# Copying a group's attention outputs out of the accumulator in two halves, with a wait of its own for each half

## The chip, the core and the metric

One Trainium2 chip; the kernel runs on one of its cores. The core has a matrix engine (PE), a vector engine (DVE), a scalar engine (ACT), a general engine (POOL), and SP, which here only issues DMAs. Each runs its own instructions in order, and they wait for each other by semaphores. The metric is the device time of one launch in microseconds (us).

## The reference

One transformer layer on x of shape (2, 1024, 256) with a context of (2, 154, 256), cut to what matters:

```
n  = layernorm(x)
kv = concat(ctx, n) @ Wkv;  q = n @ Wq            # 16 heads of 16
a  = softmax(q k^T / 4, masked where key j > query i + 154)
x  = x + (a v) @ Wout + bout
x  = x + moe_ffn(layernorm(x))                     # 8 experts, top-k by expert, gelu
```

## The kernel before

The program has three stretches: projections and layer norm (0 to 66 us), attention (66 to 236 us), and after it the output projection, the routing of tokens to experts and the expert FFN (236 to 372 us). The change is in attention.

**Groups and steps.** Attention runs over 8 groups: 2 batches by 4 groups of 4 heads (`g0` = 0 to 7, `LAST` = 7). A group has all 1024 queries and the 10 tiles of 128 keys. The key tiles are spread over six steps (`STEPS`): tile 0; 5 and 6; 4 and 7; 3, 8 and 9; 1; 2. In a step each of the 4 heads `r` has one score tile of at most 1024 columns in PSUM, of which there are three to go round (`st_ps`, six banks). For every group, step and head:

- PE makes the scores (`scores`, L1097: a matmul for each 32 keys and each stretch of columns);
- ACT takes the exponential of the whole tile in one instruction (`exps`, L863), from PSUM into `pbuf`;
- DVE puts zeros in the masked triangle of steps 1 to 5 (`masks`, L1637);
- PE multiplies with the values and adds up in `o_ps`, the last two banks of PSUM (`values`, L1121): bank 6 holds queries 0 to 511, bank 7 queries 512 to 1023. `half` 0 of a step does pieces of the upper queries, `half` 1 the rest (`VALUE_PIECES`). In steps 0, 4 and 5 this is exactly the upper bank, then the lower one.

**The order on PE is written out** (`group`, L1167 to L1172). In step s stand the scores of heads 0, 1 and 2, the upper half of the *previous* step's values, the scores of head 3, and the lower half of the previous step's values. So the values of a group's last step stand in step 0 of the next group, and the first values of the next group stand in its step 1.

**The end of a group.** When both halves of the last step are in (`pv_done`), DVE copies the whole of `o_ps`, 1024 columns, to `raw` in SBUF (`take_outputs`, L1647) and increments `raw_done`. Three things wait for that: the first values of the next group (L1111), which start the accumulator anew; the DMA of the row sums (`sums_away`, L596); and through it the DMAs that pack the outputs. SP's queue goes on with the queries and keys of the group after next (L557). Group 7 is copied by ACT instead, in two halves (`take_raw`, L877), the upper one on the semaphore `pv_upper`. Group 0 has no group ahead of it, and its first values don't wait for a copy (`if g0`, L1110).

Of the kernel before, what the change touches and what calls it, by code (L numbers as in the profile page):

```python
# [16 lines left out]
S = 1024  # L17
# [5 lines left out]
NG = 4  # L23
# [35 lines left out]
def first_query(t):  # L59
    return max(0, t * P - M)  # L60
# [11 lines left out]
NSTEP = len(STEPS)  # L72
# [14 lines left out]
def split_at_bank(c0, c1):  # L87

    out = []
    while c0 < c1:  # L90
        c = min(c1, (c0 // 512 + 1) * 512)
        out.append((c0, c))
        c0 = c
    return out


def halves(pieces):

    cut = min(range(1, len(pieces)), key=lambda i: abs(sum(p[2] - p[1] for p in pieces[:i]) - sum(p[2] - p[1] for p in pieces[i:])))
    return pieces[:cut], pieces[cut:]  # L100
# [2 lines left out]

VALUE_PIECES = [halves(sorted(((t, a, z, c0 - q0) for (t, q0, c0) in step for (a, z) in split_at_bank(q0, S)),
                              key=lambda p: -p[1])) for step in STEPS]

LAST = NB * NG - 1
# [3 lines left out]
def xattn_ffn(nc, x, ctx, Wq, Wkv, Wout, bout, Wg, W1, W2, out, rows_d, qd, kd, sums_d, recs_d, force_shift=False):  # L113
# [13 lines left out]
    with es:  # L127
# [3 lines left out]
        def sem(name):  # L131
            return es.enter_context(nc.semaphore(name))
# [29 lines left out]
        raw = mid[:, NB * KT * S:NB * KT * S + S]  # L162
# [75 lines left out]
        o_ps = ps[:, 1024 * NST:1024 * NST + 1024]  # L238
# [50 lines left out]
        pv_done = sem("pv_done")  # L289
        w1_in = sem("w1_in")  # L290
        w2_in = sem("w2_in")
        raw_done = sem("raw_done")
        packed = sem("packed")
        sums_out = sem("sums_out")
# [5 lines left out]
        pv_upper = sem("pv_upper")  # L300
# [495 lines left out]
        def _(act):  # L796
# [72 lines left out]
            def take_raw(n, half):  # L869

                if n == 0:
                    act.wait_ge(pv_upper, 1)
                    act.wait_ge(sums_out, 16 * LAST)
                    act.wait_ge(packed, 16 * GH * LAST)
                else:
                    act.wait_ge(pv_done, 2 * NG * NSTEP + 2)
                nc.scalar.copy(raw[:, 512 * half:512 * half + 512], o_ps[:, 512 * half:512 * half + 512]).then_inc(last_raw, 1)  # L877
# [7 lines left out]
            def normal(t):  # L885

                nc.scalar.activation((xn2a if t < QT else xn2b)[:, t % QT, :], xres[:, t, :], ACT.Identity,
                                     bias=shift2[:, t:t + 1], scale=rstd[:, t:t + 1]).then_inc(xn2s_done, 1)

            take_raw(0, 1)  # L890
            take_raw(1, 0)
            nc.scalar.activation(warm[:, 1:2], ones_b[0:1, 0:1], ACT.Sqrt)
            take_back(0, 1)
# [73 lines left out]
        def _(pe):  # L967
# [5 lines left out]
            def free_bank(jn):  # L973

                if jn in VJ:
                    pe.wait_ge(vcopy_done, VJ.index(jn) + 1)
                elif jn in TR:
                    pe.wait_ge(tr_done, TR.index(jn) + 1)
                elif jn in QK:
                    pe.wait_ge(lo_done, QK.index(jn) + 1)  # L980
                elif JOBS[jn][0] == "s":
                    pe.wait_ge(wgc_done, 1)
                elif JOBS[jn][0] == "w":
                    pe.wait_ge(woT_done, 1)
                elif JOBS[jn][0] == "g":
                    pe.wait_ge(extra_done, 2)
                elif JOBS[jn][0] == "l":
                    pe.wait_ge(lxT_done, JOBS[jn][1] + 1)
                elif JOBS[jn][0] == "m":
                    pe.wait_ge(lx_done, JOBS[jn][1] + 1)  # L990
                elif JOBS[jn][0] == "n":
                    pe.wait_ge(over_done, JOBS[jn][1] + 1)
                else:
                    pe.wait_ge(flag_done, JOBS[jn][1] + 1)
# [108 lines left out]
            def values(pa, s, g0, half):  # L1103


                pieces = VALUE_PIECES[s][half]
                if s == 0:
                    for jn in range(len(JOBS) - 2, len(JOBS)):
                        free_bank(jn)
                    if g0:  # L1110
                        pe.wait_ge(raw_done, g0)  # L1111
                    pe.wait_ge(v_in, g0 + 1)
                    pe.wait_ge(exp_done, (g0 * NSTEP + s) * GH + GH + NST)
                elif s == NSTEP - 1 and half == 0:
                    assert all(a >= first_query(t) + P for (t, a, z, dc) in pieces)
                    pe.wait_ge(exp_done, (g0 * NSTEP + s) * GH + GH + NST)
                else:
                    pe.wait_ge(mask_done, g0 * ((NSTEP - 1) * GH) + s * GH)
                for (t, a, z, dc) in pieces:
                    for r in range(GH):  # L1120
                        last = nc.tensor.matmul(o_ps[32 * r:32 * r + 32, a:z], v_st[pa][:, t, r, :],  # L1121
                                                pbuf[:, s % 2, r, a + dc:z + dc],
                                                start=(t == 0), stop=(t == STEP_TILES[-1][-1]), skip_group_check=True)
                if half == 1:
                    last.then_inc(pv_done, 1)
                elif g0 == LAST and s == NSTEP - 1:
                    last.then_inc(pv_upper, 1)

            def maxima(pa, g0):
# [26 lines left out]
            def values_before(half, pa, s, g0, before_g):  # L1156
                if s > 0:
                    values(pa, s - 1, g0, half)
                elif before_g is not None:
                    values(1 - pa, NSTEP - 1, before_g, half)  # L1160
# [30 lines left out]
            for half in range(2):  # L1191
                values(1, NSTEP - 1, 2 * NG - 1, half)
# [148 lines left out]
        def _(v):  # L1341
# [298 lines left out]
            def take_outputs(g0):  # L1640

                v.wait_ge(biased, TT // 2)
                v.wait_ge(pv_done, g0 * NSTEP + NSTEP + 2)
                if g0:
                    v.wait_ge(sums_out, 16 * g0)
                    v.wait_ge(packed, 16 * GH * g0)
                nc.vector.tensor_copy(raw, o_ps).then_inc(raw_done, 1)  # L1647

            def group(pa, g0, fl, before_g=None):
                with v.If(fl > 0):  # L1650
                    take_maxima(pa, g0)
                if before_g is not None:
                    take_outputs(before_g)
                masks(g0)
# [280 lines left out]
```

## Time and profile before

| | before |
|---|---|
| median of 3 runs | 374.89 us (374.08 to 375.56) |
| the profiled execution's own time | 374.39 us |
| its span, first to last instruction | 372.3 us |
| busy over the span: PE, ACT, DVE, POOL | 350.2, 265.4, 209.0, 117.1 us |
| mean granted PE clock | 0.977 of full speed |
| scores on PE, L1097 | 101.4 us in 2048 matmuls |
| values on PE, L1121 | 96.8 us in 1024 matmuls |
| exponentials on ACT, L863 | 168.6 us in 192 instructions |
| copies out of the accumulator on DVE, L1647 | 8.6 us in 7 instructions |

The profile is one execution; the 2.1 us between its time and its span lie outside the first and last instruction. "Idle before" is the time an engine stood still just ahead of a group's instructions, with what ended it. PE is the matmuls, PEld the loading of their weights, which overlaps them. Durations of consecutive ACT and PE instructions overlap in the trace, so how fast such an engine goes is read from the distance of two starts, not from a duration.

### The profile page before, as it was taken

The numbers are of one execution on the slowest core, as the hardware profiler recorded it, in microseconds if no ns is written. First come the engines' busy times: TensorE is split into PE (matmuls) and PEld (weight loads), VectorE is DVE, ScalarE is ACT, GpSimd is POOL, SyncE is SP. The second block draws the span as 40 slices with busy tenths as digits, with TensorE's granted clock in tenths as the row PEclk, the third lists the DMA queues.
The fourth block names the chain that finished last, engine by engine and source line by source line (L and its number), as shares of the span: only waits on it lengthen the run. The fifth ranks groups of instructions, "written<-read, shape, count | busy, mean of one in ns | idle before, by whom it ended". The sixth has DMA issues, their size and how long they took to land.

```text
span 372.3 us, 10987 instructions
## 1 busy us (share of the span) xinstructions
PE 350.2 (94%) x4336; PEld 227.7 (61%) x4336; DVE 209.0 (56%) x724; ACT 265.4 (71%) x385; POOL 117.1 (31%) x178
## 2 busy tenths in 40 slices
PE   8999999899999999999999999995858899999993
PEld 7757547353545444453535444584747899999992
DVE  4999788453636546463545546598788232323231
ACT  2675564999999999999999999515861545454530
POOL 5445677000000303012030303602422655555422
PEclk9999999999999999999999999999696999999998
DMA  7724798600548535562549513700660422322200
GB/s 251 192 91 130 241 251 295 209 11 3 143 122 260 126 101 138 166 162 66 126 129 267 130 38 87 243 0 2 229 225 11 139 87 73 98 81 85 61 24 31
DMA packets 37325, 47.68 MB, mean 128 GB/s; under 512 B 8764, under 2 KB 26610, under 8 KB 37265
## 3 DMA queue, kind: packets, MB, share of 16 engines
q1 hardware_dynamic: 34368, 40.26, 37.0%
q0 software_dynamic: 2560, 6.30, 5.6%
q8 instruction: 38, 0.62, 0.7%
q10 hardware_dynamic: 337, 0.32, 0.3%
q14 instruction: 22, 0.18, 0.2%
HBM read 32.71 MB, written 13.81 MB: 125 GB/s over the span
## 4 chain that ended last, share of the span: by engine, by line
PE 79%; ACT 9%; DVE 7%; issue 2%; POOL 2%; POOLq 0%
PE ps L1121 19%; PE ps L1097 18%; PE ps L1302 10%; PE ps L1314 9%; PE ps L1082 8%; ACT pbuf L863 8%; PE ps L1034 5%; PE ps L1004 2%; PE ps L1235 2%; DVE stats L1671 1%; DVE xe L1666 1%; PE ps L1291 1%; PE ps L1183 1%; POOL pbuf L759 1%; PE ps L1018 1%
## 5 line engine op out<-in xcount | busy, mean ns | idle before, releaser
L863 ACT ACTIVATE pbuf<-ps 128x1024 f32<-128x1024 f32 (+3 forms) x192 | 168.6, 1035 | 0.4 <-PE ps L1097 0.4
L1637 DVE SCALAR_TENSOR_TENSOR pbuf<-pbuf,seen 128x128 f32<-128x128 f32 (+2 forms) x288 | 74.0, 294 | 64.2 <-ACT pbuf L863 63.5
L1097 PE MATMUL ps<-q_st,k_st 98*32 98x512 bf16 (+4 forms) x2048 | 101.4, 318 | 2.8 <-ACT pbuf L863 2.6
L1121 PE MATMUL ps<-pbuf,v_st 128*32 128x512 f32 (+4 forms) x1024 | 96.8, 473 | 0.1
L1097 PEld LDWEIGHTS ps<-q_st,k_st 98*32 98x32 bf16 x2048 | 51.8, 96 | 68.3 <-issue 25.6
L729 POOL TENSOR_TENSOR mid<-mid 64x256 f32<-64x256 f32 x28 | 20.2, 751 | 74.7 <-DVE pbuf L1637 63.4
L1121 PEld LDWEIGHTS ps<-pbuf,v_st 128*32 128x32 f32 x1024 | 27.2, 109 | 24.7 <-issue 11.8
L1302 PEld LDWEIGHTS ps<-mid,piece_f 128*128 128x128 f32 x320 | 38.7, 192 | 1.6 <-issue 0.7
L1302 PE MATMUL ps<-mid,piece_f 128*128 128x128 f32 x320 | 39.0, 275 | 0.5 <-issue 0.5
L1314 PE MATMUL ps<-pbuf,mid 128*128 128x256 f32 x160 | 37.7, 379 | 0.0
L945 ACT ACTIVATE mid<-ps 128x512 f32<-128x512 f32 x20 | 11.9, 597 | 34.4 <-PE ps L1302 34.3
L1879 DVE SCALAR_TENSOR_TENSOR mid<-ps,slot_gate,mid 128x256 f32<-128x256 f32 x20 | 9.7, 484 | 46.9 <-PE ps L1314 46.9
L767 POOL DMA_INDIRECT mid<-token_rows,slot_tok x20 | 22.2, 1111 | 36.8 <-DVE mid L1879 21.5
L1082 PE MATMUL ps<-mid,pbuf 128*128 128x512 f32 (+1 forms) x80 | 32.3, 540 | 0.0
L1314 PEld LDWEIGHTS ps<-pbuf,mid 128*128 128x128 f32 x160 | 28.9, 190 | 3.1
L701 POOL COPY v_st<-wts 128x640 f32<-128x640 f32 x8 | 6.2, 779 | 71.0 <-PE ps L1121 71.0
L776 POOL DMA_INDIRECT out<-mid,slot_tok x20 | 20.1, 1007 | 17.2 <-DVE mid L1879 12.2
L935 ACT COPY piece_f<-wts 128x1024 f32 x20 | 20.9, 1046 | 4.5 <-DVE more L1857 4.0
L1235 PE MATMUL ps<-same_e,ones_b 128*128 128x128 bf16 x251 | 21.6, 251 | 0.0
L715 POOL TENSOR_TENSOR wts<-pbuf,wts 128x512 bf16<-128x512 f32 (+1 forms) x20 | 20.8, 1039 | 1.6
L840 ACT CAST wts<-ps 128x512 bf16<-128x512 f32 (+1 forms) x20 | 10.4, 524 | 15.1 <-PE ps L1082 15.1
L1082 PEld LDWEIGHTS ps<-mid,pbuf 128*128 128x128 f32 x80 | 13.6, 189 | 11.3 <-issue 10.5
(253 smaller groups left out, 382.6 us busy)
## 6 DMA issues: line engine op xcount, KB each, us to landing
wts<-in_L_ffn_W SPq DMA_DIRECT2D x16, 512.0 KB, 5.1
k_st<-k_cut SPq DMA_DIRECT2D x48, 147.2 KB, 2.9
q_st<-q_cut SPq DMA_DIRECT2D x48, 128.0 KB, 2.9
q_cut<-wts SPq DMA_DIRECT2D x8, 384.0 KB, 3.6
k_cut<-wts SPq DMA_DIRECT2D x8, 384.0 KB, 3.7
token_rows<-xe SPq DMA_DIRECT2D x4, 512.0 KB, 4.2
mid<-mid SPq DMA_DIRECT2D x28, 64.0 KB, 2.5
mid<-reciprocals SPq DMA_DIRECT2D x28, 64.0 KB, 2.3
```

What stands on the lines that cost most here:

```text
L715: nc.gpsimd.tensor_tensor(piece[:, i % NPIECES, 2, 0:w], rem[:, i % NREM, 0:w], piece[:, i % NPIECES, 1, 0:w], ALU.subtract).then_inc(low_ ...
L729: last = nc.gpsimd.tensor_tensor(mine, mine, den[at:at + GH * HD, n0:n0 + S // SCALE_CUTS], ALU.mult)
L767: pool.indirect_dma_start(xs_sb[k % XRING], None, rows_d[:, :], bass.IndirectOffsetOnAxis(slot_tok[:, k:k + 1], 0), bounds_check=T - 1, oo ...
L863: nc.scalar.activation(pbuf[:, s % 2, r, c0:c1], st_ps[(s * GH + r) % NST][:, c0:c1], ACT.Exp, scale=SCALE).then_inc(exp_done, 1)
L935: nc.scalar.copy(w1c_sb[k % 2], w1_sb[:, bass.ds(e * (KT * F), KT * F)]).then_inc(fw_done, 1)
L1082: last = nc.tensor.matmul(bk[:, 0:w], w_ap, xcT[:, b, k, c0:c0 + w], start=(k == 0), stop=(k == KT - 1))
L1097: last = nc.tensor.matmul(st_ps[(s * GH + r) % NST][c:c + 32, a:z], k_st[pa][:, r, t * P + c:t * P + c + 32], q_st[pa][:, r, q0 + a - c0:q ...
L1121: last = nc.tensor.matmul(o_ps[32 * r:32 * r + 32, a:z], v_st[pa][:, t, r, :], pbuf[:, s % 2, r, a + dc:z + dc], start=(t == 0), stop=(t = ...
L1235: nc.tensor.matmul(bank(4)[:, 0:P], ones_b[:, :], same_e[:, :], start=True, stop=True)
L1302: last = nc.tensor.matmul(bank(2 + k % 2)[:, c * P:(c + 1) * P], w1c_sb[k % 2][:, kk * F + c * P:kk * F + (c + 1) * P], xT_sb[k % 2][:, kk ...
L1314: last = nc.tensor.matmul(bank(6 + k % 2)[:, 0:D], hT_sb[k % 2][:, kk * P:(kk + 1) * P], w2c_sb[k % 2][:, kk * D:(kk + 1) * D], start=(kk ...
L1637: last = nc.vector.scalar_tensor_tensor(a, a, 3.0e38, seen[:, off:off + w], ALU.min, ALU.mult)
```

## The change

The last values matmul of the upper half now increments `pv_upper` in every group, not only in group 7. DVE's one copy becomes two: the upper 512 columns on `pv_upper`, the lower 512 on `pv_done`. The first increments a new semaphore, `raw_upper`, the second the old `raw_done`. The next group's first values wait for `raw_upper` before their upper half and for `raw_done` before their lower half. ACT's copy in group 7 waits for the same matmul as before, by a count of 8. The DMAs still wait for `raw_done`.

```diff
@@ exit copies of group 7 (ACT)
                 if n == 0:
-                    act.wait_ge(pv_upper, 1)
+                    act.wait_ge(pv_upper, 2 * NG)
@@ values (PE)
                     if g0:
-                        pe.wait_ge(raw_done, g0)
+                        pe.wait_ge(raw_done if half else raw_upper, g0)
...
                 if half == 1:
                     last.then_inc(pv_done, 1)
-                elif g0 == LAST and s == NSTEP - 1:
+                elif s == NSTEP - 1:
                     last.then_inc(pv_upper, 1)
@@ take_outputs (DVE)
                 v.wait_ge(biased, TT // 2)
-                v.wait_ge(pv_done, g0 * NSTEP + NSTEP + 2)
+                v.wait_ge(pv_upper, g0 + 1)
                 if g0:
                     v.wait_ge(sums_out, 16 * g0)
                     v.wait_ge(packed, 16 * GH * g0)
-                nc.vector.tensor_copy(raw, o_ps).then_inc(raw_done, 1)
+                nc.vector.tensor_copy(raw[:, 512:], o_ps[:, 512:]).then_inc(raw_upper, 1)
+                v.wait_ge(pv_done, g0 * NSTEP + NSTEP + 2)
+                nc.vector.tensor_copy(raw[:, 0:512], o_ps[:, 0:512]).then_inc(raw_done, 1)
```

On DVE, between two groups (`mid` is the memory that holds `raw`), there stood before:

```order
L1647 COPY mid<-ps 128x1024 [waits sums_out,packed,pv_done,biased]
L1637 SCALAR_TENSOR_TENSOR pbuf<-pbuf,seen 128x128 [waits exp_done]
L1637 SCALAR_TENSOR_TENSOR pbuf<-pbuf,seen 128x128
L1637 SCALAR_TENSOR_TENSOR pbuf<-pbuf,seen 128x128 [waits exp_done]
L1637 SCALAR_TENSOR_TENSOR pbuf<-pbuf,seen 128x128
```

and now (the changed file has its lines shifted by 3 to 5) stands:

```order
L1650 COPY mid<-ps 128x512 [waits sums_out,packed,pv_upper,biased]
L1652 COPY mid<-ps 128x512 [waits pv_done]
L1640 SCALAR_TENSOR_TENSOR pbuf<-pbuf,seen 128x128 [waits exp_done]
L1640 SCALAR_TENSOR_TENSOR pbuf<-pbuf,seen 128x128
```

One instruction became two in the same place; the masks of the next group's step 1 still follow behind.

On PE, in step 1 of a group from 1 on, the scores of head 2, the upper values of step 0, the scores of head 3 and the lower values of step 0 stood before as:

```order
L1097 MATMUL ps<-q_st,k_st 32x410 x4
L1121 MATMUL ps<-pbuf,v_st 32x512 [waits v_in,raw_done,exp_done,flag_done,vcopy_done]
L1121 MATMUL ps<-pbuf,v_st 32x512 x3
L1097 MATMUL ps<-q_st,k_st 32x512 [waits exp_done]
L1097 MATMUL ps<-q_st,k_st 32x512 x3
L1097 MATMUL ps<-q_st,k_st 32x26 x4
L1097 MATMUL ps<-q_st,k_st 32x410 x4
L1121 MATMUL ps<-pbuf,v_st 32x512 [waits v_in,raw_done,exp_done,flag_done,vcopy_done]
```

and stand now as:

```order
L1100 MATMUL ps<-q_st,k_st 32x410 x4
L1124 MATMUL ps<-pbuf,v_st 32x512 [waits v_in,raw_upper,exp_done,flag_done,vcopy_done]
L1124 MATMUL ps<-pbuf,v_st 32x512 x3
L1100 MATMUL ps<-q_st,k_st 32x512 [waits exp_done]
L1100 MATMUL ps<-q_st,k_st 32x512 x3
L1100 MATMUL ps<-q_st,k_st 32x26 x4
L1100 MATMUL ps<-q_st,k_st 32x410 x4
L1124 MATMUL ps<-pbuf,v_st 32x512 [waits v_in,raw_done,exp_done,flag_done,vcopy_done]
```

No matmul moved; one of five semaphores of the first wait is another.

## Rows read from the trace of the kernel before

**Rows 1.** Busy us of PE, PEld, DVE, ACT, POOL; PEclk, DMA; two stretches

```profile
66.60:236.00 169.40, 166.77 (x3056) 76.59 (x3052) 87.07 (x316) 168.64 (x192) 24.57 (x34) 1.00 0.47 131
236.00:372.30 136.30, 118.44 (x954) 107.41 (x946) 67.06 (x256) 61.89 (x122) 54.34 (x80) 0.94 0.27 86
```

**Rows 2.** Group of ACT by line, whole span: busy us, mean ns, idle before

```profile
L863 ACT ACTIVATE pbuf<-ps 128x1024 f32<-128x1024 f32 (+3 forms) x192 | 168.6, 1035 | 0.4 <-PE ps L1097 0.4
```

**Rows 3.** The chain that ended last, 66 to 245 us: start us, us, what

```profile
66.64 1.77 ACT pbuf L863 x2
...
87.63 3.78 ACT pbuf L863 x4
...
214.10 3.78 ACT pbuf L863 x4
```

**Rows 4.** Timeline of ACT, group 0: start us, us, engine, line, tiles, count

```profile
72.80 1.03 ACT L863 ACTIVATE pbuf<-ps 128x948 f32<-128x948 f32 x1
...
73.66 1.01 ACT L863 ACTIVATE pbuf<-ps 128x948 f32<-128x948 f32 x1
...
76.20 1.91 ACT L863 ACTIVATE pbuf<-ps 128x948 f32<-128x948 f32 x2
...
77.11 1.01 ACT L863 ACTIVATE pbuf<-ps 128x974 f32<-128x974 f32 x1
...
86.66 1.07 ACT L863 ACTIVATE pbuf<-ps 128x922 f32<-128x922 f32 x1
```

**Rows 5.** Timeline of ACT in group 1, at the same four places

```profile
93.78 1.03 ACT L863 ACTIVATE pbuf<-ps 128x948 f32<-128x948 f32 x1
...
94.80 0.96 ACT L863 ACTIVATE pbuf<-ps 128x948 f32<-128x948 f32 x1
...
97.34 0.98 ACT L863 ACTIVATE pbuf<-ps 128x948 f32<-128x948 f32 x1
...
98.18 1.01 ACT L863 ACTIVATE pbuf<-ps 128x974 f32<-128x974 f32 x1
```

**Rows 6.** Timeline of PE in group 0, 69 to 76 us

```profile
70.46 0.60 PE L1097 MATMUL ps<-q_st,k_st 98*32 98x512 bf16 x12 [0.32 <-ACT pbuf L863]
...
70.89 1.03 PE L1121 MATMUL ps<-pbuf,v_st 128*32 128x512 f32 x8
...
73.03 1.43 PE L1097 MATMUL ps<-q_st,k_st 98*32 98x512 bf16 x36
```

**Rows 7.** Timeline of all engines in group 1, 91 to 95.5 us

```profile
90.57 1.23 DVE L1647 COPY mid<-ps 128x1024 f32<-128x1024 f32 x1 [2.52 <-PE ps L1121]
...
91.45 0.60 PE L1097 MATMUL ps<-q_st,k_st 98*32 98x512 bf16 x12 [0.19 <-ACT pbuf L863]
91.89 0.64 SPq L597 DMA_DIRECT2D sums<-mid  x1
91.98 0.19 PEld L1121 LDWEIGHTS ps<-pbuf,v_st 128*32 128x32 f32 x8 [0.19 <-issue]
92.01 1.07 PE L1121 MATMUL ps<-pbuf,v_st 128*32 128x512 f32 x8
...
92.28 0.49 DVE L1637 SCALAR_TENSOR_TENSOR pbuf<-pbuf,seen 128x128 f32<-128x128 f32 x2 [0.49 <-ACT pbuf L863]
...
93.28 1.07 PE L1121 MATMUL ps<-pbuf,v_st 128*32 128x512 f32 x8
...
94.14 1.42 PE L1097 MATMUL ps<-q_st,k_st 98*32 98x512 bf16 x36
```

**Rows 8.** Timeline of PE, 88 to 90.6 us

```profile
88.27 1.03 PE L1121 MATMUL ps<-pbuf,v_st 128*32 128x512 f32 x8
...
89.56 0.86 PE L1121 MATMUL ps<-pbuf,v_st 128*32 128x410 f32 x8
```

**Rows 9.** Lines L1647 and L1666 of DVE: ns min/median/max, first and last start

```profile
L1647 DVE COPY mid<-ps x7: 1224/1225/1225, 90.6 to 217.0; 128x1024 f32<-128x1024 f32 x7
...
L1666 DVE TENSOR_TENSOR xe<-xe,ps x16: 400/422/430, 235.8 to 252.8; 128x264 f32<-128x264 f32 x16
```

More of the change, by code:

```diff
@@ L105 @@
                               key=lambda p: -p[1])) for step in STEPS]
+for _first, _second in (VALUE_PIECES[0], VALUE_PIECES[-1]):
+    assert all(p[1] >= S // 2 for p in _first) and all(p[2] <= S // 2 for p in _second)
 LAST = NB * NG - 1
@@ L291, in xattn_ffn @@
         w2_in = sem("w2_in")
+        raw_upper = sem("raw_upper")
         raw_done = sem("raw_done")
```

## The prediction

> **What bounds the kernel now.** I read the busy times by stretch first. From 66.6 to 236 us, attention, ACT is busy 168.64 of 169.40 us, and PE 166.77 at full clock [rows 1]. The table of groups says the same of ACT: 192 exponentials, 168.6 us, and only 0.4 us idle before them, once [rows 2]. So ACT sets the pace, and a PE wait is worth only what it takes from ACT. But "idle 0.4" is too coarse for this change. The durations of ACT overlap (1.03 us each, started every 0.84 to 0.91), and a late start of some tenths hides in that overlap. The reader must look at the distance of two starts.
>
> The chain of waits gives the period of a group: the first exponential of group 0 starts at 66.64, that of group 1 at 87.63, that of group 7 at 214.10 [rows 3]. Group 0 therefore takes 20.99 us, and groups 1 to 6 take (214.10 - 87.63) / 6 = 21.08 on average. Group 0 is the one that has no copy to wait for. It is a control inside the trace: 0.09 us is what the other groups pay, with whatever else differs.
>
> Where it is paid shows in ACT's starts. Between the last exponential of step 1 and the first of step 2, 0.86 us pass in group 0 (72.80 to 73.66) [rows 4] and 1.02 in group 1 (93.78 to 94.80) [rows 5]. A 948-column exponential takes 0.84 when nothing is late (97.34 to 98.18) [rows 5]. So group 1 has a stall of 0.18 us there and group 0 one of 0.02.
>
> PE shows why. In group 0 the scores of head 2 start at 70.46 and the upper values at 70.89, 0.43 us later [rows 6]. In group 1 it is 91.45 and 92.01, 0.56 us later, with the copy running from 90.57 to 91.80 and the weights loaded at 91.98 [rows 7]. From there PE runs without a gap through the lower values (93.28) to the scores of step 2 (94.14), for which ACT waits until 94.80 [rows 7].
>
> **The change part by part, against the profiled 374.39 us** (span 372.3 and 2.1 around it; the median of the runs shown, 374.89, is 0.5 higher).
>
> *The upper copy.* The previous group's upper values start at 88.27 and end at 89.30 [rows 8]. The old copy starts 0.15 us after its last matmul ended (89.56 + 0.86 = 90.42, copy at 90.57) [rows 7, 8], so the new one starts near 89.45. The trace has no copy of 512 columns. Between 264 columns in 422 ns and 1024 in 1225 [rows 9] a column costs 1.06 ns, which makes 0.68 us for 512; the bounds are those two rows, 0.42 and 1.23. It ends at 90.13 (at the upper bound 90.68), at least 1.2 us before the values want to start. DVE stands idle there: 2.52 us before the old copy [rows 7].
>
> *The lower copy.* It starts at 90.57, as the whole one did, and ends at 91.25 instead of 91.80. The lower values come at 93.28 [rows 7], 2 us later, so their wait costs nothing. Behind it on DVE stand the next masks, which wait for ACT until 92.28 [rows 7]. SP's DMA of the sums and all that follows in its queue start 0.55 us earlier, and nobody waits for them on the chain. I set the copies at 0. Without this cover the split would cost 2 x 0.68 - 1.23 = 0.14 us a group, 1.0 us in all.
>
> The Trainium skill has a rule against such splits: "VectorE: DVE Perf Modes", in its section on the errata, says that a fixed cost is paid per instruction, measured there at about 150 cycles of 0.96 GHz. By it two copies cost 0.16 us a group more than one, 1.1 us in 7 groups, if they lay on the path; the trace shows them beside an idle DVE, so the sum would stay as it is.
>
> *The first values.* With `raw_upper` long there, PE goes from the scores of head 2 to the upper values in 0.43 us, as in group 0 [rows 6], so at 91.88 instead of 92.01: 0.13 us earlier. The bounds are 0 (what holds PE is the handling of five semaphores instead of group 0's four, which the change doesn't lessen) and 0.18 (the whole stall). I take 0.13. The scores of step 2 then start at 94.01, ACT's exponential 0.66 later as now at 94.67, and ACT itself is ready at 93.78 + 0.84 = 94.62. The stall shrinks from 0.18 to some 0.03; group 0, at 0.02, agrees. That is 0.16 us gained.
>
> *What is late next.* Group 0 doesn't keep it all. From step 2 to step 3 its starts lie 0.91 apart (76.20 to 77.11) [rows 4], in group 1 0.84 (97.34 to 98.18) [rows 5]. PE is only just fast enough in these steps, and an ACT that comes earlier finds it late by 0.07 there. Net: 0.16 - 0.07 = 0.09 us a group, the same as the difference of the periods.
>
> *The added increment.* `pv_upper` is now counted up in seven more groups. Scores and lower values end with one already, and PE goes on 0.86 us after the lower values' start (93.28 to 94.14) [rows 7], so it costs nothing.
>
> *Sum.* 7 x 0.09 = 0.6 us. Routing and FFN (the 136.30 us behind 236 [rows 1]) begin earlier by that and don't change. 374.39 - 0.6 = 373.8 for an execution like the profiled one; from the median of the runs 374.89 - 0.6 = 374.3, my forecast. It is 0.16%, under the 0.5% (1.9 us) that a measurement of this kernel can tell from no change.
>
> **Rivals.**
>
> *All of the step 2 stall goes.* Group 0 enters attention cold, and its 0.07 at step 3 could be its own. Then 7 x 0.16 = 1.1 us, 373.8. For it: group 0 has extra work around it, its DMAs still in flight. Against: after step 2 a steady group has the same program as group 0.
>
> *Nothing goes.* The weights come 0.18 us after the copy's end [rows 7], and part of it may be semaphore handling that stays. Or ACT is late for a reason other than this wait. Then 374.9. Against it stands the difference of the periods.
>
> *More than 0.5% faster.* The first exponential of a group is late too: 0.97 us after the one before it (86.66 to 87.63) [rows 3, 4], which has 922 columns, where one of 948 takes 0.84. If PE's lead lasted to the end of the group, this stall of 0.13 went as well: 7 x (0.16 + 0.13) = 2.0 us, 372.9. Against: that stall follows group 0 as well, which had no copy to wait for.
>
> *Slower, by contention in the accumulator.* Until now DVE never read `o_ps` while PE wrote it. Now the upper copy (0.68 us) runs while PE adds up the lower bank. If PE stood still for that time, the scores behind it would be late for ACT by up to 0.68 us a group: 7 x 0.68 = 4.8 us, 379.7. It shows as slower than 0.5% from 0.27 us a group on. Against: the old copy reads PSUM beside scores that PE writes into other banks, and beside ACT's reads, and ACT loses nothing. From a group's first start to the last one of step 1, ACT takes 6.16 us in group 0, without a copy (66.64 to 72.80), and 6.15 in group 1, with one (87.63 to 93.78) [rows 3 to 5].
>
> "PSUM — Partial Sum Buffer" of the Trainium skill, in its section on bank collisions, says that different engines on different banks run clean, and that the hardware doesn't stall on a collision but reports an error. By it this rival has no mechanism and the sum stays; the trace of before has no row of a read of `o_ps` under PE's writes.
>
> **How the numbers follow.** The forecast has 0.54, the whole stall 0.21, nothing 0.18, the 2.0 us 0.04, the contention 0.03. The first three lie within 0.5%: 0.93. Faster has 0.04, slower 0.03. The runs of before spread from 374.08 to 375.56. The lowest with 1.1 us off gives 373.0, the highest with nothing off 375.6; that is the range, and it leaves out the two outer cases.
>
> **What would show it.** In the profile after: ACT's start of step 2 in groups 1 to 7 some 0.86 us behind the one before it, not 1.02; the start of step 3 0.91 behind, not 0.84; a period of 20.99 in groups 1 to 6; PE's upper values 0.43 after the scores of head 2; copies of about 0.68 us, the lower one at the place of the old one. A first interval still at 1.02 shows the "nothing" case; lower values of a group's last step that take longer than 0.86 us beside the copy show contention. I am wrong if the periods stay at 21.08, or if the time moves by more than 1.9 us.

## The result and the profile after

The changed kernel took 373.54 us (median of 7 runs, 372.65 to 374.23), the kernel before 374.52 us (7 runs, 374.08 to 375.56). The ratio on record is 0.9967, with a 95% interval of 0.9952 to 0.9982; it isn't the plain quotient of the two medians, which is 0.9974. Two more measurements of 12 runs each gave 0.9986 (0.9966 to 1.0006) and 0.9978 (0.9965 to 0.9992). The forecast was 374.3 us, in a range of 373.0 to 375.6 and within 0.5% of no change, and it held. The median lies 0.8 us below it. Half of that comes from the starting point, for the kernel before stood at 374.89 us by three runs and stands at 374.52 by seven; the other half is a gain of 1.0 us in these medians against 0.6 forecast. Whether the gain is 0.6 us or more is taken up with e2 and e9.

The profiled execution took 373.54 us, its span is 371.5 us. By stretch (us, busy time and count of PE, PEld, DVE, ACT, POOL, granted clock, DMA) it answers to [rows 1]:

```profile
66.00:236.00 170.00, 167.38 (x3068) 74.49 (x3060) 88.44 (x323) 168.44 (x193) 24.60 (x34) 1.00 0.48 133
236.00:371.50 135.50, 118.55 (x942) 108.41 (x938) 66.89 (x255) 61.45 (x122) 54.16 (x80) 0.93 0.26 83
```

ACT is still busy without a break as long as there are exponentials: each of the 192 starts before the one ahead of it ends, and the last ends at 233.99. The chain of waits gives the first exponential of groups 0, 1 and 7:

```profile
65.99 1.77 ACT pbuf L866 x2
...
86.98 3.78 ACT pbuf L866 x4
...
212.90 3.78 ACT pbuf L866 x4
```

Against [rows 3]: group 0 takes 20.99 us as before, and groups 1 to 6 take (212.90 - 86.98) / 6 = 20.99 instead of 21.08. Every later group now runs like the one without a copy ahead of it. The whole of attention starts 0.65 us earlier too. Most of that is there by 6 us: DVE, which waits for the second pair of x tiles, goes on at 5.31 us instead of 5.79. It is chance: the kernel before, profiled again, starts attention at 66.06 and 65.92.

The timeline of all engines in group 1, from the upper copy to the scores of step 2, answers to [rows 7, 8] (start us, us, engine, line, tiles, count, idle before):

```profile
88.80 0.69 DVE L1650 COPY mid<-ps 128x512 f32<-128x512 f32 x1 [1.39 <-PE ps L1124]
...
88.91 0.86 PE L1124 MATMUL ps<-pbuf,v_st 128*32 128x410 f32 x8
...
89.85 0.69 DVE L1652 COPY mid<-ps 128x512 f32<-128x512 f32 x1 [0.36 <-PE ps L1124]
...
90.64 0.64 SPq L600 DMA_DIRECT2D sums<-mid  x1
90.80 0.60 PE L1100 MATMUL ps<-q_st,k_st 98*32 98x512 bf16 x12 [0.19 <-ACT pbuf L866]
91.06 0.29 PEld L1124 LDWEIGHTS ps<-pbuf,v_st 128*32 128x32 f32 x8
91.23 1.03 PE L1124 MATMUL ps<-pbuf,v_st 128*32 128x512 f32 x8
...
91.63 0.49 DVE L1640 SCALAR_TENSOR_TENSOR pbuf<-pbuf,seen 128x128 f32<-128x128 f32 x2 [1.09 <-ACT pbuf L866]
...
92.51 1.03 PE L1124 MATMUL ps<-pbuf,v_st 128*32 128x512 f32 x8
...
93.37 1.43 PE L1100 MATMUL ps<-q_st,k_st 98*32 98x512 bf16 x36
```

The upper copy runs from 88.80 to 89.49, beside PE's values into the lower bank, which take 0.86 us as they did without it. The lower copy follows at 89.85 and ends at 90.54, 1.97 us before the lower values. Counted from the group's first exponential it ends 3.56 us in, where the old copy ended 4.17 us in: 0.61 us earlier, 0.55 were forecast. PE goes from the scores of head 2 (90.80) to the upper values (91.23) in 0.43 us, and the weights, which came only 0.18 us behind the old copy's end, load beside the scores (91.06). The masks wait for ACT and not for the copies (91.63). Over the 7 groups the two halves measure (ns min/median/max, first and last start):

```profile
L1650 DVE COPY mid<-ps x7: 691/691/692, 88.8 to 214.7; 128x512 f32<-128x512 f32 x7
...
L1652 DVE COPY mid<-ps x7: 690/692/692, 89.9 to 215.8; 128x512 f32<-128x512 f32 x7
```

### The profile page after: what moved, and what is told of

Same layout as the page of the kernel before. It is cut to its first block, busy times and chain, and to the rows that moved or that the text cites. A ratio compares the mean times of both kernels' runs of the same rounds, so it can differ in the third digit from the quotient of the medians.

```text
span 371.5 us, 10994 instructions
## 1 busy us (share of the span) xinstructions
PE 350.3 (94%) x4336; PEld 226.0 (61%) x4336; DVE 210.2 (57%) x731; ACT 264.8 (71%) x385; POOL 117.0 (31%) x178
## 4 chain that ended last, share of the span: by engine, by line
PE 80%; ACT 9%; DVE 6%; issue 2%; POOL 2%; POOLq 0%
PE ps L1124 19%; PE ps L1100 18%; PE ps L1305 10%; PE ps L1317 9%; PE ps L1085 8%; ACT pbuf L866 8%; PE ps L1037 5%; PE ps L1238 3%; PE ps L1007 1%; DVE stats L1676 1%; DVE xe L1671 1%; PE ps L1294 1%; PE ps L1186 1%; POOL pbuf L762 1%; PE ps L1021 1%
## 5 line engine op out<-in xcount | busy, mean ns | idle before, releaser
L1100 PEld LDWEIGHTS ps<-q_st,k_st 98*32 98x32 bf16 x2048 | 49.6, 96 | 70.3 <-issue 27.1
L1238 PE MATMUL ps<-same_e,ones_b 128*128 128x128 bf16 x251 | 22.6, 258 | 0.0
```

The lines of the kernel that those rows point to most:

```text
L1100: last = nc.tensor.matmul(st_ps[(s * GH + r) % NST][c:c + 32, a:z], k_st[pa][:, r, t * P + c:t * P + c + 32], q_st[pa][:, r, q0 + a - c0:q ...
L1238: nc.tensor.matmul(bank(4)[:, 0:P], ones_b[:, :], same_e[:, :], start=True, stop=True)
```

## The experiments

The first exponentials of groups 1 and 7 stand in every profile's chain of waits; a sixth of their distance is the period of a group, in which chance outside attention has no part. "Gap" is the time from the start of head 2's scores to the start of the first upper values in step 1. The ratios are those on record for the runs; they differ from the quotients of the medians by up to 0.002.

| run | groups 1 and 7 start | period us | gap us | ratio to before (95% interval) |
|---|---|---|---|---|
| before | 87.63, 214.10 | 21.08 | 0.56 | |
| the changed kernel | 86.98, 212.90 | 20.99 | 0.43 | 0.9967 (0.9952 to 0.9982) |
| e1, before itself | 87.05, 213.79 | 21.12 | | 0.9996 (0.9979 to 1.0013) |
| e2, changed again | 88.53, 214.45 | 20.99 | | 0.9986 (0.9966 to 1.0006) |
| e3, both copies waited for | 87.07, 213.01 | 20.99 | 0.43 | 0.9984 (0.9967 to 1.0000) |
| e4, lower copy first | 87.40, 214.49 | 21.18 | 0.65 | 1.0018 (1.0000 to 1.0035) |
| e5, a third copy ahead | 88.17, 219.56 | 21.90 | 1.37 | 1.0138 (1.0116 to 1.0160) |
| e6, ACT copies the upper half | 87.32, 216.19 | 21.48 | | 1.0057 (1.0036 to 1.0078) |
| e7, changed, masks turned | 87.57, 213.58 | 21.00 | | 0.9971 (0.9955 to 0.9986) |
| e8, before, masks turned | 87.79, 214.20 | 21.07 | | 0.9991 (0.9975 to 1.0008) |
| e9, changed a third time | 87.71, 213.63 | 20.99 | | 0.9978 (0.9965 to 0.9992) |
| e10, before itself again | 86.91, 213.35 | 21.07 | | 0.9991 (0.9976 to 1.0006) |

### e1, e2, e9, e10: how large is the gain?

e1 and e10 are the kernel before, e2 and e9 the changed one, unedited. For e1:

> The kernel before, unchanged, timed against itself. It gives the spread of a ratio without a cause, and a second profile. Every theory: ratio 1.000, period of groups 1 to 6 21.08 us, step 2's first exponential 1.02 us behind the one before it. In the profiles so far attention began 0.65 us earlier in the changed kernel, because the first inputs landed earlier; if that is chance, this run's start of attention lies anywhere between 65.9 and 66.7 us.

For e2:

> The changed kernel again. Theory A (the trace's account: 7 groups by 0.09 us and nothing else): ratio 0.9984, 0.6 us. Theory B (the change also moves something outside attention, worth another 0.4 to 0.6 us): ratio 0.997, and the profile shows the stretch after attention, or the one before it, shorter than the unchanged kernel's profiles do. Period 20.99 in both.

For e9:

> The changed kernel a third time, since its two ratios so far, 0.9967 and 0.9986, leave open whether it gains the 0.6 us that its periods show or twice that. Theory A (0.6 us): ratio 0.9984. Theory B (1.2 us): 0.9968. The period of groups 1 to 6 is 20.99 us in both; under B some other stretch must be shorter by 0.6 us than in both profiles of the kernel before.

For e10:

> The kernel before against itself once more, as the ruler for the run beside it. Both theories: 1.000, period 21.07 to 21.08 us. The distance of this ratio from 1 is what a ratio of that run can be off without a cause.

The period separates the kernels each time: 20.99 in all three profiles of the changed one; 21.08, 21.12 and 21.07 in those of before (the 21.12 has one group of 21.35, the others 21.06 to 21.12). The ratios don't: the changed kernel has 0.9967, 0.9986 and 0.9978, mean 0.9977, and the unchanged one against itself 0.9996 and 0.9991, mean 0.9994. Between the two means lie 0.0017, 0.6 us. Beside each other on one chip the medians are 374.31 and 374.42 (e2, e1), and 373.84 and 374.47 (e9, e10): 0.1 and 0.6 us apart. The 0.6 us of the periods agree with that. The second theory wanted another stretch to be shorter. None is. Attention starts at 65.92 to 66.64 us in the three profiles of before and at 65.92 to 66.72 in those of the changed kernel, and from the end of the last exponential to the end of the span the kernel before takes 137.0 to 137.1 us, the changed one 137.2 to 137.5. The times alone don't exclude a further 0.5 us.

Much of what sets e2 apart is the granted clock. Five of its 12 executions have a mean clock of 0.965 or 0.969, one of e9's 12 has, and none of the first seven of the changed kernel. Without the executions under 0.97, picked after the fact, the medians are 373.48 and 374.31 (e2, e1), and 373.76 and 374.40 (e9, e10): 0.8 and 0.6 us apart. More on this clock stands in the last section.

### e3: is it the wait for their own half?

```diff
-                        pe.wait_ge(raw_done if half else raw_upper, g0)
+                        pe.wait_ge(raw_done, g0)
```

> Two copies, but the next group's first values wait for both, in both halves. Theory C (what counts is that the last copy ends at some 0.55 us earlier; a wait for their own half adds nothing): the lower copy is over 0.6 us before the values can start, so the period is 20.99 and the ratio that of the changed kernel. Theory D (the wait for their own half is what brings the gain): the period is back near 21.08 and the ratio 1.000.

The chain of waits of e3, groups 1 and 7:

```profile
87.07 3.78 ACT pbuf L866 x4
...
213.01 3.78 ACT pbuf L866 x4
```

The period is (213.01 - 87.07) / 6 = 20.99, the changed kernel's to the hundredth, and the gap is 0.43 us. Theory C holds: the wait for their own half brings nothing here. What helps is that half the copy is done before the last values are in, so that the last copy ends 0.69 us behind its start instead of 1.23. It ends 0.52 to 0.55 us before the upper values' weights load, early enough for both halves.

### e4 and e5: what a later copy costs

e4 copies in the other order; the DMAs wait for both.

```diff
-                nc.vector.tensor_copy(raw[:, 512:], o_ps[:, 512:]).then_inc(raw_upper, 1)
                 v.wait_ge(pv_done, g0 * NSTEP + NSTEP + 2)
                 nc.vector.tensor_copy(raw[:, 0:512], o_ps[:, 0:512]).then_inc(raw_done, 1)
+                nc.vector.tensor_copy(raw[:, 512:], o_ps[:, 512:]).then_inc(raw_upper, 1)
```

> The two copies in the other order, both behind the last values: lower, then upper. The upper half is out 0.14 us later than with the whole copy. If the wait for the copy is what makes step 2 late, the first values start 0.57 to 0.70 + 0.0 us behind the scores of head 2 (0.56 before), step 2's first exponential comes 1.16 us behind the one before it, the period is 21.08 + 0.14 = 21.22, and the time is 7 x 0.14 = 1.0 us over before: ratio 1.003. If the five semaphores' handling holds PE, all stays at 0.56, 1.02 and 21.08, ratio 1.000.

The timeline of e4 in group 2, DVE, PE and PEld:

```profile
111.55 0.69 DVE L1652 COPY mid<-ps 128x512 f32<-128x512 f32 x1 [2.54 <-PE ps L1125]
112.16 0.68 DVE L1653 COPY mid<-ps 128x512 f32<-128x512 f32 x1
...
112.40 0.60 PE L1101 MATMUL ps<-q_st,k_st 98*32 98x512 bf16 x12 [0.19 <-ACT pbuf L867]
...
113.02 0.19 PEld L1125 LDWEIGHTS ps<-pbuf,v_st 128*32 128x32 f32 x8 [0.28 <-issue]
113.05 1.06 PE L1125 MATMUL ps<-pbuf,v_st 128*32 128x512 f32 x8
```

The two copies overlap by 0.08 us, so the upper one is out at 112.84, 0.06 us later than one whole copy would be, not 0.14. The weights load at 113.02, and the gap is 0.65 us. The period is 21.18, 0.10 over before; 21.22 and a ratio of 1.003 were expected (1.0018 measured). The overlap takes 0.08 us off the expected 0.14, and the first copy starts 0.18 us behind the end of the last values, where the old one started 0.15 behind. So a split gains nothing by itself, when neither half starts early and the half wanted first is copied last. A split with the upper half first but no earlier start was not run; there the wait for their own half might count.

e5 puts the lower copy a second time between the two. PE's lower values wait for the second of the three, the DMAs for all:

```diff
+                v.wait_ge(raw_done, g0 + 1)
+                nc.vector.tensor_copy(raw[:, 0:512], o_ps[:, 0:512]).then_inc(raw_again, 1)
                 nc.vector.tensor_copy(raw[:, 512:], o_ps[:, 512:]).then_inc(raw_upper, 1)
```

> Lower copy, then the same lower copy once more, then the upper one: the upper values' copy ends two half copies and a wait between them behind the end of the whole copy, some 0.9 us later than before. In e4, 0.14 us of lateness made the interval before step 2's first exponential 1.11 us where it was 1.00 to 1.02. If PE waits for this copy and ACT for PE one to one: first values 1.4 to 1.5 us behind the scores of head 2, that interval 1.84 to 1.95 us, period 20.99 + 0.91 to 1.0 = 21.9 to 22.0 (the 0.07 us at step 3 is hidden), time 5.8 to 6.4 us over before, ratio 1.015 to 1.017. If ACT had slack to make up for it, the period would stay under 21.5 and the ratio under 1.008.

The timeline of e5 in group 2:

```profile
113.89 0.60 PE L1103 MATMUL ps<-q_st,k_st 98*32 98x512 bf16 x12 [0.19 <-ACT pbuf L869]
...
114.37 0.68 DVE L1657 COPY mid<-ps 128x512 f32<-128x512 f32 x1
...
115.23 0.19 PEld L1127 LDWEIGHTS ps<-pbuf,v_st 128*32 128x32 f32 x8 [1.00 <-issue]
115.26 1.06 PE L1127 MATMUL ps<-pbuf,v_st 128*32 128x512 f32 x8 [0.77 <-ACT pbuf L869]
...
116.79 0.96 ACT L869 ACTIVATE pbuf<-ps 128x948 f32<-128x948 f32 x1 [0.39 <-PE ps L1103]
```

The copy ends at 115.05 and the weights load at 115.23, the gap is 1.37 us and the period 21.90. The profile puts PE's 0.77 us down to ACT, but the last exponential that these values need (step 0, head 3) had ended at 113.84; the copy is what came last. In the kernel before (also in e1, e8, e10), in e4 and here the weights load 0.18 us behind the end of the last copy, after 39 of 42 copies, and 0.21 to 0.23 us after the other three. In the changed kernel PE waits for as many semaphores and has group 0's gap of 0.43 us. So it is the copy that holds PE, not the number of semaphores. Set against the changed kernel, the gap grows by 0.13, 0.22 and 0.94 us (before, e4, e5) and the period by 0.09, 0.19 and 0.91. Behind a slack of 0.03 to 0.04 us, PE's lateness reaches ACT one to one.

Two things in e5 came out otherwise than expected. Step 2's first exponential was to start 1.84 to 1.95 us behind the one before it and starts 1.27 behind: the lateness of PE already reaches the last exponential of step 1 (head 3, the row of 116.79), whose scores stand behind the upper values. And the ratio is 1.0138 where 1.015 to 1.017 was expected, though the medians lie 5.9 us apart, inside the expected 5.8 to 6.4.

### e6: work from the idle engine to the busy one

In group g0 ACT copies the upper half of the group before, behind its third exponential; DVE copies the lower half alone.

```diff
+                        if g0 and s == 0 and r == 2:
+                            act.wait_ge(pv_upper, g0)
...
+                            nc.scalar.copy(raw[:, 512:], o_ps[:, 512:]).then_inc(raw_upper, 1)
```

> The changed kernel with the upper half copied by ACT, behind the third exponential of the next group, instead of by DVE. It takes work from an idle engine to the one that sets the pace. 512 columns cost ACT 0.48 us from start to start (1024 cost 0.90, 948 cost 0.84, 0.82 ns a column and 0.06). Theory ACT-bound: period 20.99 + 0.48 - 0.07 = 21.4, 2.9 us over the changed kernel and 2.3 over before, ratio 1.006. Theory PE-bound (ACT has hidden slack): period under 21.1, ratio 0.998 to 1.000.

ACT in group 2 of e6:

```profile
110.62 1.03 ACT L867 ACTIVATE pbuf<-ps 128x1024 f32<-128x1024 f32 x1
...
111.53 0.60 ACT L874 COPY mid<-ps 128x512 f32<-128x512 f32 x1
...
111.99 1.07 ACT L867 ACTIVATE pbuf<-ps 128x1024 f32<-128x1024 f32 x1
```

The copy takes 0.46 to 0.48 us of ACT's time (111.53 to 111.99 by starts, 111.65 to 112.13 by ends), and the period grows by 0.49 over the changed kernel, to 21.48; 21.4 was expected. ACT sets the pace. I had subtracted 0.07 us for a stall at step 3 that would hide some of it. That wasn't there, the first sign that the stall wasn't one.

### e7 and e8: the stall at step 3 that was none

Steps 1 and 2 lay the mask of their second key tile first, and the upper values, which read that tile alone, wait for it alone.

```diff
-                        for (t, q0, c0) in STEPS[s]:
+                        early = s in (1, 2)
+                        for (t, q0, c0) in (STEPS[s][::-1] if early else STEPS[s]):
...
+                            if early and t == STEPS[s][-1][0]:
+                                last.then_inc(mask_first, 1)
@@ values
+                elif s in (1, 2) and half == 0:
+                    pe.wait_ge(mask_first, g0 * 2 * GH + s * GH)
```

e7 has this on top of the change, e8 on top of the kernel before. For e7:

> The changed kernel, and in steps 1 and 2 the mask of the second key tile is laid first, with a semaphore of its own, for which the upper values wait (they read that tile alone). In the changed kernel PE starts the upper values of step 1 at 94.75 behind the second mask, where its scores were done at 94.55. If this is what makes ACT late by 0.07 us at step 3, the interval there is 0.84 and not 0.91, the period 20.92, in all 8 groups 0.6 us less than the changed kernel, ratio 0.997 to before. If step 3 is late for another reason: period 20.99, ratio 0.998 to 0.999.

For e8:

> The turned masks in the kernel before, with its one copy. In groups 1 to 7 step 3 isn't late there, since the wait for the copy has held ACT back by 0.16 us in step 2. So if the two limits stand one behind the other, the turned masks bring nothing in these groups (period 21.08) and 0.07 us in group 0 (20.92 instead of 20.99): ratio 1.000. If the two gains add up, the period is 21.01 and the ratio 0.998.

Both keep their periods: 20.99 in e7 (21.07 in one group of the six) and 21.07 in e8. For groups 1 to 7 of e8 that was expected. The 20.92 us expected for e7's groups and for group 0 of e8 did not come: both measure 20.99. The last exponential of step 2 and the first of step 3 in group 2 of e7:

```profile
118.12 1.03 ACT L867 ACTIVATE pbuf<-ps 128x948 f32<-128x948 f32 x1
...
118.97 1.07 ACT L867 ACTIVATE pbuf<-ps 128x974 f32<-128x974 f32 x1
```

and in the changed kernel:

```profile
117.53 1.03 ACT L866 ACTIVATE pbuf<-ps 128x948 f32<-128x948 f32 x1
...
118.43 1.00 ACT L866 ACTIVATE pbuf<-ps 128x974 f32<-128x974 f32 x1
```

By starts the "stall" went, 0.85 us apart instead of 0.90. By ends (start plus duration) it never was there: 119.15 to 120.04 is 0.89 us, 118.56 to 119.43 is 0.87. Each of these is made of four rounded numbers and can be off by 0.02; in the nanoseconds of the traces they are 0.876 and 0.875. The exponential that starts earlier lasts longer, 1.07 instead of 1.00. Here ACT starts the next instruction 0.18 and 0.13 us (0.10 to 0.24 over all of the changed kernel's exponentials) before the one before it ends, and gives nothing out any sooner for that. e7's ratio of 0.9971 lies among the changed kernel's three and its period is no better, so it isn't shown to be a faster version.

The ends also tell how long an exponential takes ACT when nothing is late. In the changed kernel the distance from the end of one to the end of the next goes by the width of the next alone: 0.831 us for 922 columns, 0.853 for 948, 0.876 for 974 and 0.916 for 1024, within 0.01 us. The 24 exponentials of a group add up to 8 x 0.916 + 8 x 0.853 + 4 x 0.876 + 4 x 0.831 = 20.98 us, and the period is 20.99. So step 3 is not late, its tiles are wider, and attention now runs at the pace of ACT's own work. What groups 1 to 7 of each run have on top stands in one or two places of a group. Single groups have another 0.05 to 0.28 us at their first exponential (one each in before, e1 and e7).

| run | over the width's own time, us | at |
|---|---|---|
| before | 0.10 in group 1, 0.08 in groups 2 to 7 | first exponential of step 2 |
| changed, e3, e7 | none | |
| e4 | 0.19 (0.22 in one group) | first exponential of step 2 |
| e5 | 0.50 and 0.41 | last of step 1, first of step 2 |
| e6 | 0.49 | last of step 0, behind ACT's copy |

## Why the prediction was right

**ACT sets the pace, and a stall hides in "idle 0.4".** Right. e6 shows the pace; e4 and e5 show that lateness of PE in step 1 passes on. But the advice that goes with it, there and in the section on time and profile before, to look at the distance of two starts, is wrong for a single stall.

**Group 0 as the control.** Right, and the best step of the working: 20.99 against 21.08 gave 7 x 0.09 = 0.6 us before anything was run, and the changed kernel's period is 20.99.

**The copies.** 0.68 us was worked out for 512 columns from two rows, 0.691 was measured; they cost nothing where they lie. Two of them take 2 x 0.691 - 1.225 = 0.157 us more of DVE than one. That lies off the path. The fixed cost per instruction that the Trainium skill gives in the errata section of "VectorE: DVE Perf Modes", about 150 cycles, came to an estimate of 0.16 us; the durations agree with it. Back to back in e4 the two overlap, and the second is out only 0.06 us later than one whole copy would be.

**The first values.** 0.13 us earlier, as stated, and semaphore handling is excluded as the cause: with the same five semaphores the changed kernel has group 0's gap.

**The two terms of the sum.** Here the working failed, and the sum hid it: "0.16 us gained" at step 2 and "0.07 late next" at step 3 were both read from starts. Distances of starts add up to the right period over a whole group, which is why the net was right; each by itself also holds how much two exponentials overlap. The rows that show it are exponentials with their durations. In the kernel before, group 1, the ends lie at 94.81 and 95.76 at step 2, 0.95 apart [rows 5], in group 0 at 73.83 and 74.67, 0.84 apart [rows 4]. In nanoseconds that is 0.951 and 0.853, and 0.937 in groups 2 to 7. So the stall that PE could take from ACT was 0.10 us in group 1 and 0.08 in the six others, 0.60 us in all, not 7 x 0.16. At step 3 the row that [rows 4] lack, the exponential of 76.20 by itself, is

```profile
76.20 1.03 ACT L863 ACTIVATE pbuf<-ps 128x948 f32<-128x948 f32 x1
```

It ends at 77.23 and the next at 78.12, 0.89 us, against 98.32 to 99.19, 0.87, in group 1 [rows 5]; in nanoseconds 0.876 and 0.877. So nothing is given back: the term "late next", 0.07 us in the sum, is 0. In the changed kernel (start us, us), at step 2 and step 3 of group 1:

```profile
93.14 1.03 ACT L866 ACTIVATE pbuf<-ps 128x948 f32<-128x948 f32 x1
...
94.00 1.01 ACT L866 ACTIVATE pbuf<-ps 128x948 f32<-128x948 f32 x1
...
96.54 1.03 ACT L866 ACTIVATE pbuf<-ps 128x948 f32<-128x948 f32 x1
...
97.44 1.01 ACT L866 ACTIVATE pbuf<-ps 128x974 f32<-128x974 f32 x1
```

the ends lie 0.84 (94.17, 95.01) and 0.88 apart (97.57, 98.45), as in group 0. The right 0.09 us thus stands on the comparison of the periods. The two terms are no support for it: both are too large by the same 0.07 us, which cancels because the starts of a group add up to its period.

**The rivals.** "All of the step 2 stall goes", 1.1 us, had a chance of 0.21. Its mechanism is what happened, for the whole stall went and nothing came late behind it; its 1.1 us fell because the stall was 0.6 us in all. The 2.0 us rested on the same reading for the start of a group. By ends the first exponential of a group comes 0.92 us behind the one before it, in the kernel before (0.97 once) and in the changed one, and 1024 columns take that much anyway: there was no stall of 0.13 us. "Nothing goes" fell with the period. The contention in the accumulator did not come: PE's lower values take 0.86 us beside the copy and without it.

**What the change says of itself.** The prediction took it that PE waits for its own half only, and that this brings the gain. e3 shows that splitting the copy and starting its upper half early does it without such a wait. The prediction had the numbers for it (lower copy out at 91.25, upper values wanted at 91.88) and didn't draw the conclusion.

## What to carry to other kernels

Where a pattern repeats, look for the one repetition that lacks the thing to be removed: its period is a measured forecast, and it nets out what comes late next. On an engine whose instructions overlap in the profile, read lateness from the distance of two ends, not of two starts, and compare it with that distance for an instruction of the same width. And where a copy is waited for, first ask how much of it can be done before its last input arrives; a finer wait on top of that is worth something only if the shorter copy is still late.

## What the runs showed that was not expected

One profile of the changed kernel (e2) lost 1.6 us in group 0, whose first exponential is at 65.92 and group 1's at 88.53. The rows by stretch (columns as above, the granted clock is the third number from the end):

```profile
68.00:70.00 2.00, 1.37 (x32) 0.51 (x36) 0.00 (x0) 2.00 (x3) 0.00 (x0) 1.00 0.28 99
70.00:72.00 2.00, 2.00 (x24) 0.62 (x20) 0.99 (x4) 2.00 (x3) 0.00 (x0) 0.55 1.00 373
72.00:74.00 2.00, 2.00 (x28) 0.60 (x22) 0.60 (x3) 1.22 (x2) 0.00 (x0) 0.60 0.88 317
74.00:78.00 4.00, 4.00 (x104) 2.19 (x99) 1.87 (x8) 3.38 (x5) 0.00 (x0) 1.00 0.02 5
```

For some 4 us PE was granted 0.55 and 0.60 of its full clock on average, most of it at the lower of its two levels, 1.2 GHz. Just before, it had run at full clock and been busy for 1.37 of 2 us. The profile of e5 has such a dip too, in the same place (granted clock 0.86, 0.50 and 0.78 from 68 to 74 us, and 22.59 us for group 0); the other ten kept the full clock there, over the same instructions and after PE had been busy for 1.23 to 1.39 of the 2 us before. Why the clock fell in these two stays open.

The dip costs 22.60 - 20.99 = 1.61 us, more than twice what the change brings. It also shows in the mean clock of an execution: the two profiles with a dip have the lowest of the twelve, 0.965 and 0.961. Of the 31 executions of the changed kernel, the six with a mean clock of 0.965 or 0.969 took 374.70 to 375.68 us, the 25 others, at 0.971 or more, 372.65 to 374.61. So the clock is one reason why single times of this kernel spread; that each of the six had such a dip isn't shown, since only one was profiled. The period inside one profile meanwhile repeats to 0.01 us in most groups.
